# Query and key projections of two token tiles at a time instead of one

### What is the reference?

```python
def _L0_xattn_ref(q, k, v, attention_mask, Wq, bq, Wk, bk, Wv, bv, Wp, bp):
    wq = (q @ Wq + bq).reshape(B, S, H, Dh).transpose(0, 2, 1, 3)
    wk = (k @ Wk + bk).reshape(B, S, H, Dh).transpose(0, 2, 1, 3)
    wv = (v @ Wv + bv).reshape(B, S, H, Dh).transpose(0, 2, 1, 3)
    scores = jnp.einsum('bhqd,bhkd->bhqk', wq, wk) / jnp.sqrt(jnp.asarray(Dh, wq.dtype))
    scores = jnp.where(causal, scores, mask_value)
    scores = scores + attention_mask[:, None, None, :]
    att = jax.nn.softmax(scores, axis=-1)
    out = jnp.einsum('bhqk,bhkd->bhqd', att, wv)
    out = out.transpose(0, 2, 1, 3).reshape(B, S, H * Dh)
    return out @ Wp + bp

def _L0_ffn_ref(x, router_gate, w_gate, router_up, w_up, router_down, w_down):
    # _moe_linear: sum over 8 experts of the top-2 routing weight times x @ expert_w[e].T
    g = _moe_linear(xt, router_gate, w_gate)
    u = _moe_linear(xt, router_up, w_up)
    inter = jax.nn.silu(g) * u
    d = _moe_linear(inter, router_down, w_down)
    return d.reshape(b, s, h)

# x: (8, 128, 128), ctx_1024: (8, 128, 128), 16 heads of 8
x = _layernorm(x + _L0_attn_ref(x, ...))      # gated convolution and decay scan
x = _layernorm(x + _L0_xattn_ref(x, ctx_1024, ctx_1024, ...))
x = _layernorm(x + _L0_ffn_ref(x, ...))
```

### What was edited?

`K` and `Q` each handle a pair of tiles. A matmul streams 256 columns, and a projection fills two banks. `LOW`, `KS` and `QS` have one buffer each, which holds a pair of tiles, where they had two buffers of one tile each. `Q` becomes a job of the shared bank pairs, so that `K` and `Q` of a pair of tiles follow each other on the same banks, and `Q` waits there until the key stack is written. The eviction of `K` waits for the transposed scores of both tiles of the pair before. `K` and `Q` of tiles 1 and 2 leave `EARLY`; those of tiles 2 and 3 are placed in the schedule of tile 1, and so on. Steps `VM` and `ST` stand up to one and a half expert products earlier than before. In the lines of `EARLY` only the parts that differ are shown.

```diff
--- before.py
+++ after.py
@@ -14,6 +14,8 @@
 P = 128
 B = 8
 HB = 4
+TP = 2
+W2 = TP * P
 TAPS = 7
 PAD = TAPS // 2
 ROW = P + 2 * PAD
@@ -54,11 +56,12 @@
-EARLY = [
...
-         ('ST', 0, 1), ('K', 1), ('KE', 1), ('VM', 1), ('PV', 0, 0), ('W', 9), ('PV', 0, 1), ('WO', 0), ('Q', 1), ('W', 11), ('N2', 0), ('W', 10), ('QE', 1), ('X2', 0), ('LG', 0),
...
-         ('NM', 1), ('V', 2), ('K', 2), ('A', 1), ('Q', 2), ('KE', 2), ('QE', 2)]
-TILE_AT = [2.0, 1.5, 2, 2, 2, 5, 5, 6.5, 10.0, 10, 11, 11.5, 12.5, 14, 15, 16.5, 17.5, 19.5, 20.0, 20.5]
+EARLY = [
...
+         ('ST', 0, 1), ('VM', 1), ('PV', 0, 0), ('W', 9), ('PV', 0, 1), ('WO', 0), ('W', 11), ('N2', 0), ('W', 10), ('X2', 0), ('LG', 0),
...
+         ('NM', 1), ('V', 2), ('A', 1)]
+TILE_AT = [2.0, 4, 4, 5.5, 10.0, 10, 11, 11.5, 12.5, 14, 15, 16.5, 17.5, 19.5, 20.0, 20.5]
+PAIR_AT = [6.5, 7, 7.5, 8]
 SPAN = {1: (-1.5, 10.0), 2: (7, 24)}
 BRANCH_AT = [0, 7.6, 10.5, 12, 18, 19.9]
@@ -74,11 +77,13 @@
     nxt = t + 1
-    steps = [("A", t), ("K", nxt), ("Q", nxt), ("KE", nxt), ("QE", nxt), ("VM", nxt), ("ST", t, 0), ("ST", t, 1),
-             ("PV", t, 0), ("PV", t, 1), ("S", nxt, 0), ("WO", t), ("S", nxt, 1), ("N2", t), ("NM", nxt),
-             ("X2", t), ("LG", t), ("V", t + 2), ("XE", 4 * t), ("XE", 4 * t + 1)]
-    steps = list(zip(TILE_AT, steps))
-    return [(at, step) for at, step in steps if step[0] == "XE" or step[1] < B]
+    steps = [("A", t), ("VM", nxt), ("ST", t, 0), ("ST", t, 1), ("PV", t, 0), ("PV", t, 1), ("S", nxt, 0), ("WO", t),
+             ("S", nxt, 1), ("N2", t), ("NM", nxt), ("X2", t), ("LG", t), ("V", t + 2), ("XE", 4 * t),
+             ("XE", 4 * t + 1)]
+    steps = [(at, step) for at, step in zip(TILE_AT, steps) if step[0] == "XE" or step[1] < B]
+    if t % TP == TP - 1 and nxt < B:
+        steps += list(zip(PAIR_AT, [("K", nxt // TP), ("KE", nxt // TP), ("Q", nxt // TP), ("QE", nxt // TP)]))
+    return steps
 def expert_plan(t):
@@ -214,9 +219,9 @@
         RSTD = sb("RSTD", [P, B])
         X1T = sb("X1T", [P, B * P])
-        LOW = sb("LOW", [P, 2, NG * P], F32R)
-        QS = sb("QS", [P, 2, NG, P], F32R)
-        KS = sb("KS", [P, 2, NG, P], F32R)
+        LOW = sb("LOW", [P, NG * W2], F32R)
+        QS = sb("QS", [P, NG, W2], F32R)
+        KS = sb("KS", [P, NG, W2], F32R)
         QSA = sb("QSA", [P, NG, P], F32R)
         VB = sb("VB", [P, 2, P])
         VM = sb("VM", [P, 2, NS, P])
@@ -400,9 +405,13 @@
             return (ITH[:, :], ITL[:, :]) if t + 1 < B else (XH[:, 0, 0:I], XL[:, 0, 0:I])
+        def tile_of_pair(t):
+            return slice(t % TP * P, (t % TP + 1) * P)
         plan = schedule()
-        jobs = [x for x in plan if x[0] in ("K", "S", "ST")]
+        jobs = [x for x in plan if x[0] in ("K", "Q", "S", "ST")]
         def pair_bank(*job):
             n = jobs.index(job)
@@ -506,9 +515,9 @@
                     half = slice(HB * h, HB * h + HB)
                     pool.wait_ge(d_mv, h + 1)
                     inv_sqrt(RSTD[:, half], MV[:, half, 1], 1.0, LN_EPS, HB).then_inc(p_r1, 1)
-                elif what == "Q" and args[0] % HB == 0:
-                    h = args[0] // HB
+                elif what == "Q" and args[0] * TP % HB == 0:
+                    h = args[0] * TP // HB
                     pool.wait_ge(pe_x1, h + 1)
                     half = Y[:, HB * h:HB * h + HB, :]
                     g.tensor_tensor(half, half, RO[:, None, R_BP:R_BP + P].broadcast_to([P, HB, P]), ALU.add)\
@@ -567,9 +576,9 @@
             def low_rows(j, bank, low):
                 act.wait_ge(pe_p, j + 1)
-                if j >= 2:
-                    act.wait_ge(d_st, j - 1)
-                s.activation(LOW[:, j % 2, :], PS[:, bank, :], ACT.Copy, scale=low).then_inc(a_low, 1)
+                if j:
+                    act.wait_ge(d_st, j)
+                s.activation(LOW[:, :], flat(PS[:, bank:bank + 2, :]), ACT.Copy, scale=low).then_inc(a_low, 1)
             for x in plan:
                 what, args = x[0], x[1:]
@@ -610,11 +619,11 @@
                     s.activation(GATE[:, :], PS[:, B_GC[h], :], ACT.Tanh, bias=HGB[:, :], scale=0.5)\
                         .then_inc(a_tg, 1)
                 elif what == "KE":
-                    t, = args
-                    low_rows(2 * t, pair_bank("K", t), CO[:, C_KLOW:C_KLOW + 1])
+                    u, = args
+                    low_rows(2 * u, pair_bank("K", u), CO[:, C_KLOW:C_KLOW + 1])
                 elif what == "QE":
-                    t, = args
-                    low_rows(2 * t + 1, pair_bank("K", t) + 1, CO[:, C_QLOW:C_QLOW + 1])
+                    u, = args
+                    low_rows(2 * u + 1, pair_bank("Q", u), CO[:, C_QLOW:C_QLOW + 1])
                 elif what == "O":
                     h, = args
                     act.wait_ge(d_y, h + 1)
@@ -678,6 +687,8 @@
                 if what == "K":
+                    pe.wait_ge(d_st, 2 * t + 1)
+                elif what == "Q":
                     pe.wait_ge(d_st, 2 * t + 2)
                 elif what == "S":
                     pe.wait_ge(d_max, 2 * t + p + 1)
@@ -698,14 +709,14 @@
                 return mm(PS[:, bank, :].rearrange("p (b t) -> p b t", b=HB), DIAG[:, k, :],
                           XT[:, HB * h:HB * h + HB, k:k + P], start=k == 0, stop=k == TAPS - 1)
-            def project(bank, w, xt, t, cols, n):
+            def project(pair, w, xt, u, cols, n):
                 for g in range(NG):
-                    c = slice(g * P, (g + 1) * P)
-                    mm(PS[:, bank, c], w[:, g, :], xt[:, t * P:(t + 1) * P], start=True, stop=False)
-                    tokens = A_T + t * P
-                    last = mm(PS[:, bank, c], AUX[0:n, cols + g * P:cols + (g + 1) * P],
-                              AUX[0:n, tokens:tokens + P], start=False, stop=True)
+                    out = PS[:, pair + g // 2, g % 2 * W2:(g % 2 + 1) * W2]
+                    mm(out, w[:, g, :], xt[:, u * W2:(u + 1) * W2], start=True, stop=False)
+                    tokens = A_T + u * W2
+                    last = mm(out, AUX[0:n, cols + g * P:cols + (g + 1) * P],
+                              AUX[0:n, tokens:tokens + W2], start=False, stop=True)
                 return last
             for x in plan:
@@ -736,18 +747,19 @@
                     elif k == 2 * TAPS - 1:
                         last.then_inc(pe_cc, 1)
                 elif what == "K":
-                    t, = args
-                    if t == 0:
+                    u, = args
+                    if u == 0:
                         pe.wait_ge(ld_k, NLK)
                         pe.wait_ge(c_aux, 4)
-                    b = free_pair("K", t)
-                    project(b, WK, CT, t, A_K, A_ROWS).then_inc(pe_p, 1)
+                    b = free_pair("K", u)
+                    project(b, WK, CT, u, A_K, A_ROWS).then_inc(pe_p, 1)
                 elif what == "Q":
-                    t, = args
-                    pe.wait_ge(a_x1, t // HB + 1)
-                    if t == 0:
+                    u, = args
+                    pe.wait_ge(a_x1, u * TP // HB + 1)
+                    if u == 0:
                         pe.wait_ge(c_dve, 2)
-                    project(pair_bank("K", t) + 1, WQ, X1T, t, A_Q, A_QROWS).then_inc(pe_p, 1)
+                    b = free_pair("Q", u)
+                    project(b, WQ, X1T, u, A_Q, A_QROWS).then_inc(pe_p, 1)
                 elif what == "V":
                     t, = args
                     if t == 1:
@@ -777,16 +789,17 @@
                 elif what == "S":
                     t, p = args
-                    pe.wait_ge(d_st, 2 * t + 2)
+                    pe.wait_ge(d_st, 2 * (t // TP) + 2)
                     b = free_pair(*x)
+                    c = tile_of_pair(t)
                     for s in range(2):
                         mm(PS[:, b + s, :].rearrange("p (g k) -> p g k", g=NG), IDB[:, :],
                            CM[:, None, :].broadcast_to([P, NG, P]), start=True, stop=False, skip_group_check=True)
                     for g in range(NG):
                         for s in range(2):
                             r = 32 * (2 * p + s)
-                            last = mm(PS[:, b + s, g * P:(g + 1) * P], QS[r:r + 32, t % 2, g, :],
-                                      KS[r:r + 32, t % 2, g, :],
+                            last = mm(PS[:, b + s, g * P:(g + 1) * P], QS[r:r + 32, g, c],
+                                      KS[r:r + 32, g, c],
                                       start=False, stop=g == NG - 1, skip_group_check=True)
                     last.then_inc(pe_s, 1)
                 elif what == "A":
@@ -804,10 +817,11 @@
                     t, p = args
                     pe.wait_ge(d_qsa, t + 1)
                     b = free_pair(*x)
+                    c = tile_of_pair(t)
                     for g in range(NG):
                         for s in range(2):
                             r = 32 * (2 * p + s)
```

(23 more changed lines are left out.)

### Where does the old version spend its time?

How to read it: one execution, slowest core, us unless ns; L and a number is a source line. 1 busy time by engine, 2 the same in 40 slices (tenths; PEclk the granted TensorE clock), 3 DMA queues, 4 the chain that set the end, 5 groups by cost and what they waited for, 6 DMA issues and landing times.

```text
span 337.8 us, 5178 instructions
## 1 busy us (share of the span) xinstructions
PE 305.9 (91%) x1995; PEld 221.8 (66%) x1995; DVE 200.3 (59%) x558; ACT 87.5 (26%) x158; POOL 104.9 (31%) x119
## 2 busy tenths in 40 slices
PE   6578867699999959999999999999999999999993
PEld 2244436456767737777877787777777868778772
DVE  4948482664174776436843775387538656754364
ACT  4344436114213302141124022302231141121010
POOL 2636556451202711260306030503140350320001
PEclk9959987678599978999999999999999999999998
DMA  7713253000000000000000000000000000000000
GB/s 243 287 62 114 72 189 124 0 2 1 2 0 0 3 0 3 0 2 0 2 8 2 3 7 0 2 2 8 1 2 2 8 1 2 9 2 8 2 0 16
DMA packets 5554, 10.04 MB, mean 30 GB/s; under 512 B 917, under 2 KB 3349, under 8 KB 5525
## 3 DMA queue, kind: packets, MB, share of 16 engines
q1 hardware_dynamic: 4666, 8.77, 7.8%
q10 hardware_dynamic: 864, 0.94, 0.9%
HBM read 9.19 MB, written 0.52 MB: 29 GB/s over the span
## 4 chain that ended last, share of the span: by engine, by line
PE 76%; DVE 15%; POOL 3%; ACT 3%; issue 2%; POOLq 0%; DVEq 0%
PE PS L878 26%; PE PS L926 13%; PE PS L705 7%; PE PS L707 4%; PE PS L854 4%; PE PS L698 3%; PE PS L810 3%; PE PS L821 3%; DVE Y L1031 2%; PE PS L788 2%; PE PS L824 2%; DVE NM L1059 2%; PE PS L901 2%; PE PS L783 2%; PE PS L800 1%
## 5 line engine op out<-in xcount | busy, mean ns | idle before, releaser
L878 PE MATMUL PS<-WH,XH 128*128 128x512 f32 x128 | 58.5, 457 | 0.0
L547 POOL TENSOR_TENSOR ROOM<-X,CGU 128x512 f32<-128x512 f32 x32 | 33.0, 1042 | 61.2 <-PE PS L854 45.1
L878 PE MATMUL PS<-WL,XH 128*128 128x512 f32 x128 | 52.0, 406 | 0.0
L878 PE MATMUL PS<-WH,XL 128*128 128x512 f32 x128 | 51.9, 405 | 0.0
L1140 DVE TENSOR_TENSOR XL<-PS,XH 128x512 fp32r<-128x512 f32 x32 | 22.0, 688 | 33.5 <-ACT XH L652 33.4
L652 ACT CAST XH<-PS 128x512 fp32r<-128x512 f32 x32 | 18.8, 586 | 59.8 <-PE PS L854 59.8
L878 PEld LDWEIGHTS PS<-WH,XL 128*128 128x128 f32 x128 | 24.9, 195 | 6.1
L878 PEld LDWEIGHTS PS<-WH,XH 128*128 128x128 f32 x128 | 24.8, 194 | 4.9
L878 PEld LDWEIGHTS PS<-WL,XH 128*128 128x128 f32 x128 | 25.2, 197 | 2.7
L530 POOL TENSOR_SCALAR_AFFINE_SELECT PT<-PT 128x1024 f32<-128x1024 f32 x16 | 17.6, 1104 | 23.3 <-ACT PT L635 23.3
L926 PE MATMUL PS<-WH,ITH 128*128 128x512 f32 x56 | 24.6, 439 | 0.0
(11 more groups left out here) (164 smaller groups left out, 561.5 us busy)
## 6 DMA issues: line engine op xcount, KB each, us to landing
ROOM<-w_gate SPq DMA_DIRECT2D x4, 512.0 KB, 8.2
ROOM<-w_up SPq DMA_DIRECT2D x4, 512.0 KB, 4.0
ROOM<-w_down SPq DMA_DIRECT2D x4, 512.0 KB, 4.4
RO<-rows SPq DMA_DIRECT2D x1, 516.0 KB, 7.4
X<-x_tok ACTq DMA_DIRECT2D x1, 512.0 KB, 3.7
XT<-x_t SPq DMA_DIRECT2D x2, 256.0 KB, 6.0
CT<-ctx_t SPq DMA_DIRECT2D x1, 512.0 KB, 5.6
y_out<-ROOM SPq DMA_DIRECT2D x8, 64.0 KB, 1.5
```

The costliest lines, as they stand in the source:

```text
L547: g.tensor_tensor(XE[:, k % 2, :, :], X[:, t, None, :].broadcast_to([P, 4, P]), CGU[:, t, r, 4 * q:4 * q + 4, None].broadcast_to([P, 4, P] ...
L878: last = mm(PS[:, product_bank(t, r), :], a[:, r, cut], w[:, r, e * I:(e + 1) * I], start=e == 0 and n == 0, stop=e == E - 1 and n == 2)
```

### How fast was the old version?

| | |
|---|---|
| time, median of 3 | 337.09 us (336.87 to 338.12) |
| profiled execution, its own time | 339.52 us |
| its span in the profile | 337.8 us |
| busy share of TensorE, VectorE, ScalarE, GpSimd | 91%, 59%, 26%, 31% |
| share of TensorE in the chain that ended last | 76% |
| of it the lines of the projections, L705 and L707 | 7% and 4% |
| TensorE busy from 45 to 64 us | 13.69 of 19.00 us, mean granted clock 0.75 |
| TensorE busy from 64 to 77 us | 10.36 of 13.00 us, mean granted clock 0.70 |

### What was predicted before the run?

It took TensorE as the bound where the change acts, and the first tile's chain latency before 77 us. Saving 21 us, less 7 (stalls), 1 (evictions) and 3 (filled waits), gave 10 us: 327 us, range 320 to 334 us.

### What happened to the run time?

The kernel now needs 7.1% more time.

The changed kernel takes 362.03 us (median of 10 runs, 359.56 to 363.63), where the kernel before took 341.91 us in runs spread over the same time (336.87 to 345.20). Some executions of the kernel before are slow ones with a lower mean granted clock (one at 0.943 took 337.06 us, one at 0.914 took 345.62 us), and the ratios in this document compare fast ones alone. The ratio is 1.0706, with a 95% interval of 1.0649 to 1.0764: slower by 7%.

A forecast was written before the change was run, and what follows sets the result against it.

The forecast's parts named there:

- TensorE bounds the steady state: Where the change acts TensorE is the bound: between 141 and 181 us it is busy for all 40.00 us.
- The saving of 21 us: Projections of all eight tiles: a pair costs what one tile did, removing some 21 us of TensorE work.
- 0.68 us for a wide group: Projection group at 256 columns: 0.24 us per fp32 record and 0.2 us for the AUX product, 0.68 us in all.
- way to slower: Projections: 256-column fp32 records take twice 0.21 us, AUX twice 0.25 us; nothing saved, stalls remain, 345 us; slower had chance 0.05.
- The stall of 1.9 us between the two projections: Between K and Q: Q waits for K's stack, reckoned at 2.6 us, with 0.7 us of products between.
- The 0.5 us before the key projection: Before K: it follows the exponentials of the tile before closely, costing 0.5 us more in each of three pairs.
- The larger evictions of the first pair: At the start: the first pair's larger evictions delay the first scores by 1 us.
- had only filled waits: Before the experts start: about 3 us of the removed projections had only filled waits, so this is subtracted from the saving.
- a smaller danger: At the new stalls: they might lengthen the stretch at a lower granted clock; no size or separate chance given.
- The waits that the sum did count (7 us): Around K and Q: 1.9 us stall plus 0.5 us before K, 2.4 us in each of three pairs, 7 us.

### Why was the prediction wrong?

The forecast was 327 us, 10 us faster; measured were 362.03 us, 7% slower.

The main cause is the granted clock. The change put the projections of two tiles on one bank pair, with a wait of 1.0 to 1.7 us between the key and the query projection (4.5 us in three pairs). TensorE also waits another 1.2 us, five times, before the transposed scores, whose operand is not ready. In the last two of the three pairs the clock fell from its upper level (1.00, 2.4 GHz) to its lower one (0.50, 1.2 GHz) for 10.2 us each, and the query projection cost 6.6 us instead of 3.8; around the first pair it stayed at the lower level for 27 us.

Two changes to the waits show it. With the query projection only placed two expert products later the kernel took 343.47 us in place of 362.03 us. In the profiled executions TensorE's idle time was then no smaller (46.0 against 45.2 us), but the same 1899 matmuls took 295.0 us in place of 311.8 us. With the eviction of the keys made shorter (their low parts left out), so that 4.5 us of waits went, the kernel took 344.50 us, and the same matmuls took 10.2 us less.

The Trainium skill, page "TensorE: Matmul & The Clock Gate", section "HAM oscillation — how this bites in real kernels", describes a fall to the lower level in a wait of some 3 to 5 us between two bursts of matmuls. The trace agrees in that the clock fell in a wait, but no wait near the falls of the last two pairs was longer than 1.74 us, and with each 256-column matmul cut into two of 128 columns (378.48 us) the clock fell inside a run of them, ahead of the wait; here the measurement decides.

Point by point:

- TensorE bounds the steady state: right. It was busy for all 113.00 us from 137 to 250 us before the change.
- The saving of 21 us was mis-sized. It rested on 0.68 us for a wide group (an fp32 product of two records and one product of the bias rows). A wide group measured 0.94 us: 0.63 us for the two records, where 0.48 was estimated, and 0.31 us for the bias rows, where 0.2 was. A narrow one takes 0.67 us and serves one tile. The eight tiles need 32 wide groups, 30.1 us, in place of 64 narrow ones, 42.9 us, so the saving is 12.8 us at full clock. The estimate took 256 columns as half of the 0.48 us that it read for a record of 512 columns. A straight line through that and the 0.21 us for 128 columns, the other row it quoted, gives 0.30 us; 0.31 us was measured. The way to slower that it named, in which 256 columns cost twice 128 and nothing is saved, did not come true either.
- The stall of 1.9 us between the two projections was nearly right: 1.7, 1.7 and 1.0 us. The 0.5 us before the key projection measured 1.1, 0.2 and 0.2 us. Together 6.1 us where 7 were forecast.
- The larger evictions of the first pair were to delay the first scores by 1 us. They start 2.5 us later, in the first row below (before) and the second (changed). The delay cost nothing further on: the key projection of tile 1, 2.8 us, no longer stands ahead of the products of tile 0's exponentials with the values, which start at 55.33 us against 55.15 us before.

```profile
40.85 0.61 PE L783 MATMUL PS<-CM,IDB 128*128 128x512 bf16 x2 [0.45 <-DVE QS L950]
...
43.38 0.60 PE L796 MATMUL PS<-CM,IDB 128*128 128x512 bf16 x2 [1.41 <-DVE QS L964]
```

- Not in the sum: the wait for the operand of the transposed scores, five times 1.2 us, 6.1 us where the kernel before had 0.5 us. Two things opened it. The scores were moved one expert product closer to the transposes that feed them (one, not up to one and a half, as the section on the change has it), and the next tile's query projection, 2.6 us, no longer stands between the two. With the scores put back, and the pair's steps one product later, 2.6 us of these waits were left; the kernel took 349.13 us by the median of four, 12.9 us less than as changed, and its clock did not fall in the last two pairs. The diff showed the move; the prediction passed over it.
- Of the early projections, those that "had only filled waits" were put at 3 us. That fits the query projection of tile 1 (3.6 us from 60.31 us on): without it TensorE waits 5.1 us for the normalized tile, where it waited 1.7 us, and the router's product stands at 66.35 us against 66.42 us. So up to this point the saving of tile 1 came to nothing, its key half by the later first scores and its query half by this wait. The projections of tile 2, taken out, brought the first gate product forward by 3.8 us (76.39 against 80.14 us). In exchange the projections of tiles 2 and 3 moved into tile 0's gate products. Even with both placements mended (the scores put back, and the query projection behind about two and a half expert products) this stretch took 30.3 us against 20.1 us.
- The step that failed is the sentence that called a longer stretch at a lower clock "a smaller danger". It got no price. Yet the profile before showed clocks of 0.75 and 0.70 from 45 to 77 us, where TensorE had waits. The waits that the sum did count (7 us) were charged at their own length only. The traces show about 19 us for the clock, a part of it in the steady stretch, where it had been 1.00 throughout.

The sum from the two traces: TensorE's idle time grew by 13.3 us. Its busy time should have fallen by the 12.8 us of the saving and grew by 5.9 us, so about 18.7 us went into the same work at a lower clock. The mean granted clock gives the same size as an estimate: its shortfall from 1.00 times the span is 22.0 us before (0.935, 337.8 us) and 41.4 us after (0.884, 357.0 us). Some 5 us of it lie around each of the last two pairs (0.88 where it was 1.00) and some 8 us between 77 and 142 us (0.74 against 0.87). By this estimate the change would have come out about even without the clock, and not 10 us faster.

What stays open is what the clock reacts to. Either of two edits kept it at 1.00 in the last two pairs: the wait before the query projection taken away, with the waits before the transposed scores left at 1.2 us, and the scores put back, with 1.3 us left before the query projection. With both of these edits and each 256-column matmul cut into two of 128 columns the kernel took 369.47 us in place of 343.00 us: the clock fell inside a run of 5.4 us of narrow projections, with waits of only 0.5 and 0.2 us ahead, where the wide ones ran at 1.00 behind the same waits. So no single wait explains it, and the width of the projections makes a difference; how these are weighed was not measured. At the first pair (tiles 2 and 3) no edit kept the clock up: with the short eviction the window from 80 to 100 us still has 0.50, and with the query projection two products later 0.70. Nor was it tried to keep the projections of tile 2 ahead of the experts: with one buffer for a pair of tiles their place is still in use there.

With both placements mended the kernel took 343.00 us, ratio to the kernel before 1.0108 (1.0040 to 1.0176): the wide matmuls then gain 0.9 us per pair (64.6 against 65.5 us) in the steady state and lose more than that at the start.

### What carries over to other kernels?

Price a new wait on TensorE twice: at its own length, and again for the work behind it at half clock; here the kernel without 4.5 us of its waits was 12.5 us shorter in the profiled executions and 17.5 us by the medians. When work is gathered into larger pieces on shared banks, put enough dense, independent work between the pieces to cover the eviction, since the position of the query projection and its eviction in the list was worth 18.6 us. And read every moved step in a diff for the wait that it shortens or opens, also where the steps look like a side matter.

### What was unexpected of the hardware?

An fp32 product with a full set of weights costs 0.42 us for 128 streamed columns and 0.63 us for 256, both as two records; a product of 5 or 3 rows of rounded fp32 costs 0.25 us for 128 columns and 0.31 us for 256, and one of 128 rows and 512 columns costs 0.23 us (all from start to start at full clock). So in a step from 128 to 256 columns the fp32 product costs half as much again, and the one of a few rows a quarter more.

At half clock TensorE stayed busy with projections, but for two waits of 1.1 and 1.0 us, and the clock did not rise: in the changed kernel the whole window from 80 to 100 us, with TensorE busy for 17.84 us, has a granted clock of 0.50.

```profile
80.00:100.00 20.00, 17.84 (x42) 9.31 (x41) 1.92 (x2) 3.15 (x5) 2.19 (x2) 0.50 0.00 0
```
